# A graph network on one core: the ordering of the edges in one block, the four attention layers in one block, and the scatters divided anew

## The chip, the core and the metric

The kernel runs on one core of a Trainium2 chip. The metric is device microseconds for one execution, read as the median of several runs. The program is written engine by engine: TensorE (PE in the profile; PEld is its weight load), VectorE (DVE), ScalarE (ACT), GpSimd (POOL) and SyncE (SP) each have their own list of instructions, and they meet only at semaphores and at the ends of blocks. A `with nc.Block()` ends when all five engines have ended their part of it; no engine starts on the next block earlier.

## The reference, cut to what matters

There are 3125 nodes of 128 numbers and 50000 edges (src, dst, kind of 8). Four attention layers come first; three other graph layers follow, each with a residual and a layer norm.

```python
def gat_conv(x, src, dst, W, a_src, a_dst, bias):        # edges and one loop per node: 53125
    h = (x @ W).reshape(n, 4, 32)
    e = leaky_relu(alpha_src[src] + alpha_dst[dst], 0.2)  # alpha = einsum(h, a)
    ex = exp(e - segment_max(e, dst)[dst])
    out = segment_sum(h[src] * (ex / segment_sum(ex, dst)[dst]), dst)
    return out + bias
x = ln(x + gat4(relu(gat3(relu(gat2(relu(gat1(x))))))))
x = ln(x + relational(x))   # segment_sum over src of (x W_kind)[dst]; norm; self loop
x = ln(x + sage(x))         # mean over src of x[dst]
x = ln(x + mean_conv(x))    # mean over dst of x[src], x itself beside it
```

## The kernel before

A node is written as 25 groups (G) of 125 places (L). Edges are worked on in chunks of 128. For a segment sum the rows h[src] of a chunk are gathered from DRAM by one indirect DMA that POOL issues, DVE makes a one-hot matrix of the targets' places, and PE adds the product into the PSUM columns of the chunk's group. This needs the edges sorted by target group (448 chunks) and, for the later layers, sorted by source group too (416 chunks).

**The ordering** (lines 143 to 776) makes both orders on the core, in eleven blocks, one after the other:

- `read_edges` loads the edges (three DMAs of SP) and fills the DRAM list `by_source` with zeros (four DMAs of SP, waited for in the block).
- `place` ranks the edges by source group in four blocks: sums of one-hots (DVE, PE, ACT; POOL works out `group_points` beside it, the callback `beside`), starts of the groups (DVE), ranks (`pick`: POOL makes the starts, PE adds them up, DVE picks), and whole and lane.
- `target_rows` works out the row in `by_source` of each edge. `scatter` (line 193) writes 125 edges by one indirect DMA of POOL; 400 of them write all edges.
- `rank_in_columns` (DVE, ACT and PE) ranks edges within columns of 125. POOL issues scatters 0 to 149 in the same block.
- `segment_starts` (DVE almost alone) runs 25 groups through a scan of 400 columns and four operations that split the running sum into a whole part and a lane.
- `rank_all` looks the starts up by matmul, and DVE picks them.
- `permute` makes two one-hots for each of 400 columns on DVE (`lanes` of 128 columns times a value, `chunks` of 448 columns), and PE adds their products up into the sorted list. POOL issues scatters 150 to 299 (`EARLY` is 300) in the same block and waits until all have landed.

Then `load_attention` loads the attention weights, `prepare_attention` turns them, `transposed_lists` makes the masks of the sorted list, and `load` fetches x: four more blocks.

**An attention layer** (`attention_layer`, one block each) goes: PE turns y and multiplies it with W by groups of three (`turn`, `multiply`), ACT lifts, DVE takes the result into `k.h`, SP stores it to the DRAM table. POOL waits for the store (`stored`), and then issues 440 gathers (`sweep_gpsimd`, line 1168), 8 for a buffer, 28 buffers (`HELD`); a buffer is used again when its block has been swept. Meanwhile DVE and PE look up the scores (`lookup_*`) and work out the weights (`weights_*`). In the sweep DVE weighs each buffer when it has landed (line 1201) and PE adds it up (lines 1223 and 1232). After its gathers POOL issues 25 more scatters in each of the four layers (`LATER` is 25). The next layer begins on DVE with `total` (line 1294) and `norm`; after the fourth `attention_result` begins with `total`.

The other layers (from `load_others` on) gather in the same way with 416, 416 and 440 indirect DMAs.

Of the kernel before, what the change touches and what calls it, by code (L numbers as in the profile page):

```python
# [52 lines left out]
EARLY = 300  # L53
LATER = (CE - EARLY) // 4
# [80 lines left out]
def place_and_group(k, dve, slot, place, group):  # L135

    nc, ch = k.nc, k.dve_step
    ch(dve, nc.vector.tensor_scalar(place, slot, 1.0 / G, -0.48, ALU.mult, ALU.add))
    ch(dve, nc.vector.tensor_scalar(place, place, ROUND, -ROUND, ALU.add, ALU.add))
    ch(dve, nc.vector.scalar_tensor_tensor(group, place, -float(G), slot, ALU.mult, ALU.add))  # L140


def read_edges(k, src, dst, kind):

    nc = k.nc
    with nc.Block() as block:
        @block.sync
        def _(sp):
            sp.dma_start(k.raw[:, 0, :], src.rearrange("(p c) -> p c", p=LP)).then_inc(k.loaded.sem, 16)
# [29 lines left out]
def target_rows(k):  # L179

    nc = k.nc
    with nc.Block() as block:
        @block.vector
        def _(dve):
            ch = k.dve_step
            ch(dve, nc.vector.scalar_tensor_tensor(k.t0[0:LP, 0:CE], k.lane[0:LP, 0:CE], float(KS),
                                                   k.chunk[0:LP, 0:CE], ALU.mult, ALU.add))
            ch(dve, nc.vector.tensor_copy(k.row_of[:, :], k.t0[0:LP, 0:CE]))
            ch(dve, nc.vector.tensor_copy(k.late_row[:, :], k.row_of[:, EARLY:]))
            ch(dve, nc.vector.tensor_copy(k.late_pair[:, :, :], k.pair[:, EARLY:, :]))  # L190
# [10 lines left out]
def place(k, parts, cols, digits, width, padded, chunks, group_row, beside):  # L201
# [62 lines left out]
    with nc.Block() as block:  # L264
        @block.vector
# [72 lines left out]
    with nc.Block() as block:  # L338
        @block.vector
        def _(dve):  # L340
# [11 lines left out]
            for h in range(2):  # L352
                pick(dve, turns - 1, h)

# [13 lines left out]
        def _(pe):  # L368
            pe.sem_inc(k.pe_done.sem, 2)
            with pe.Fori(0, turns) as t:  # L370
                for h in range(2):
                    pe.wait_ge(k.dve_done.sem, 2 * t + (k.dve_done.base + h + 1))
                    pe.wait_ge(k.marks_ready.sem, 2 * t + (k.marks_ready.base + h + 1))
                    pe.wait_ge(k.pool_done.sem, 2 * pool_steps * t + (k.pool_done.base + pool_steps * (h + 1)))
# [9 lines left out]
                    last.then_inc(k.pe_done.sem, 1)  # L384
    k.marks_free.base += 2 + 2 * turns
# [15 lines left out]
def group_points(k, pool):  # L401
# [11 lines left out]
    for at, to in ((8.0, a), (16.0, b), (24.0, c)):  # L413
        ch(pool, nc.gpsimd.tensor_scalar(to, g, at, None, ALU.is_ge))
    join(r, a, b, ALU.add)
    scale(x, r, 1.0, 1.0)
    join(x, x, c, ALU.subtract)
    join(r, r, c, ALU.add)
    scale(r, r, -8.0, 0.0)
    join(r, r, g, ALU.add)  # L420
    scale(y, b, -2.0, 2.0)
    join(y, y, a, ALU.add)
    scale(z, a, -2.0, 3.0)
    join(z, z, b, ALU.add)
    join(z, z, c, ALU.add)
# [12 lines left out]
def rank_in_columns(k):  # L438


    nc = k.nc

    def turned(t):
        return k.ps[:, 512 * (t % 2):512 * (t % 2) + QUAD * LP]

    def counted(t):
        return k.ps[0:L, 512 * (2 + t % 2):512 * (2 + t % 2) + QUAD * G]

    def matched(t):
        return k.ps[0:LP, 512 * (4 + t % 2):512 * (4 + t % 2) + QUAD * LP]  # L450

    with nc.Block() as block:
        @block.gpsimd
        def _(pool):
            scatter(k, pool, k.row_of, k.pair, 0, EARLY // 2)

        @block.vector
        def _(dve):
            def mark(t):
                c = slice(QUAD * t, QUAD * (t + 1))  # L460
                if t >= 2:
                    dve.wait_ge(k.turned.sem, k.turned.at(t - 1))
                nc.vector.tensor_copy(k.at_place[t % 2][:, :, L:], k.point[:, c, :])
                nc.vector.tensor_tensor(k.at_place[t % 2][:, :, 0:L], col(k.dst_place[:, c], L),
                                        row(k.count16[0:LP, 0:L], QUAD), ALU.is_equal)
                nc.vector.tensor_tensor(k.in_group[t % 2][:, :, :], col(k.dst_group[:, c], G),
                                        row(k.count16[0:LP, 0:G], QUAD), ALU.is_equal).then_inc(k.marks_ready.sem, 1)

            def take(t):
                dve.wait_ge(k.turned.sem, k.turned.at(t + 1))  # L470
                nc.vector.tensor_copy(k.met[:, :, QUAD * t:QUAD * (t + 1)],
                                      counted(t).rearrange("l (c g) -> l g c", g=G)).then_inc(k.taken.sem, 1)

            mark(0)
            mark(1)
            for t in range(QUADS):
                take(t)
                if t + 2 < QUADS:
                    mark(t + 2)

        @block.scalar
        def _(act):
            def lift(t):
                act.wait_ge(k.turned.sem, k.turned.at(t + 1))
                nc.scalar.copy(flat(k.place_rows[:, QUAD * t:QUAD * (t + 1), :]), turned(t)).then_inc(k.lifted.sem, 1)

            def sift(t):
                act.wait_ge(k.matched.sem, k.matched.at(t + 1))
                if t >= 2:
                    act.wait_ge(k.summed.sem, k.summed.at(t - 1))  # L490
                nc.scalar.activation(k.earlier[t % 2][:, :], matched(t), ACT.Relu,
                                     bias=k.minus[0:LP, :]).then_inc(k.sifted.sem, 1)

            lift(0)
            for t in range(QUADS):
                if t + 1 < QUADS:
                    lift(t + 1)
                sift(t)

        @block.tensor  # L500
        def _(pe):
            def turn(t):
                pe.wait_ge(k.marks_ready.sem, k.marks_ready.at(t + 1))
                if t >= 2:
                    pe.wait_ge(k.lifted.sem, k.lifted.at(t - 1))
                    pe.wait_ge(k.taken.sem, k.taken.at(t - 1))
                for j in range(QUAD):
                    nc.tensor.matmul(turned(t)[:, LP * j:LP * (j + 1)], k.at_place[t % 2][:, j, :],
                                     k.ident16[0:LP, 0:LP], start=True, stop=True)
                    last = nc.tensor.matmul(counted(t)[:, G * j:G * (j + 1)], k.at_place[t % 2][:, j, 0:L],  # L510
                                            k.in_group[t % 2][:, j, :], start=True, stop=True)
                last.then_inc(k.turned.sem, 1)

            def match(t):
                pe.wait_ge(k.lifted.sem, k.lifted.at(t + 1))
                if t >= 2:
                    pe.wait_ge(k.sifted.sem, k.sifted.at(t - 1))
                nc.tensor.matmul(matched(t), k.ident16[0:LP, 0:LP], row(k.late16[0:LP, 0:LP], QUAD), start=True,
                                 stop=False, skip_group_check=True)
                for j in range(QUAD):  # L520
                    to = matched(t)[:, LP * j:LP * (j + 1)]
                    edge = k.place_rows[:, QUAD * t + j, :]
                    last = nc.tensor.matmul(to, edge, edge, start=False, stop=False, skip_group_check=True)
                last.then_inc(k.matched.sem, 1)

            def add(t):
                pe.wait_ge(k.sifted.sem, k.sifted.at(t + 1))
                for j in range(QUAD):
                    c = 3072 + QUAD * t + j
                    last = nc.tensor.matmul(k.ps[0:LP, c:c + 1], k.earlier[t % 2][:, LP * j:LP * (j + 1)],  # L530
                                            k.ones16[0:LP, 0:1], start=True, stop=True)
                last.then_inc(k.summed.sem, 1)

            turn(0)
            for t in range(QUADS):
                if t + 1 < QUADS:
                    turn(t + 1)
# [1431 lines left out]
```

## Time and profile before

| | |
|---|---|
| median of 3 runs | 5545.4 us (5541.36 to 5545.81) |
| the profiled execution | 5546.38 us; its span 5544.7 us |
| busy, share of the span | POOL 3525.3 us (64%), PE 2662.4 (48%), DVE 2464.3 (44%), PEld 2425.8 (44%), ACT 425.3 (8%) |
| mean granted clock of TensorE | 0.639 |

The span runs from the first to the last instruction of the program. Busy times overlap, since the engines run beside each other. A POOL line with DMA_INDIRECT is the making of one indirect DMA (a gather or a scatter) on POOL, not the transfer. "Idle before" is how long the engine had stood still before an instruction, and the arrow names what ended that. An arrow to an engine with a q (PEq L452) names an instruction of that engine's sequencer, here the meeting at the start of the block of that line; "issue" is time in which the engine waited for nothing that the profile shows.

### The profile page before, as it was taken

Reading aid. Unit: us, or ns where it says so; the run is one execution under the profiler, and the core shown is the slowest. Engines: PE = TensorE matmul, PEld = TensorE weight load, DVE = VectorE, ACT = ScalarE, POOL = GpSimd, SP = SyncE. Lnnn points to the kernel's source line nnn. Section 1 sums busy time; section 2 is a strip of 40 time slices with the busy share of each in tenths; the row PEclk is TensorE's granted clock in tenths of the full one; section 3 lists DMA queues with packets and bytes.
Section 4 is the critical chain, followed back from the end, with each engine's and each line's share of the span. In section 5 each row is a group of like instructions: output and inputs, shape, how many; then the busy total and the mean of one; then the engine's idle time right before and its main releaser. Section 6 shows DMA issues by size and latency. Waiting matters only on the chain. (4 is left out here: it accounts for less than half of the span.)

```text
span 5544.7 us, 65061 instructions
## 1 busy us (share of the span) xinstructions
PE 2662.4 (48%) x20860; PEld 2425.8 (44%) x20861; DVE 2464.3 (44%) x3609; ACT 425.3 (8%) x753; POOL 3525.3 (64%) x3514
## 2 busy tenths in 40 slices
PE   4702553645354643645445542356662333446664
PEld 2601213644353543635444542146661333346664
DVE  6639994873168622874258622411114111321113
ACT  1700000011000210011000210000000000100001
POOL 6740572777767776777767776047772777357772
PEclk9855775677566966678566865655555555655555
DMA  0000002411243113511233112221111111211111
GB/s 8 3 1 0 2 2 75 123 48 53 42 116 83 53 53 54 137 50 54 52 91 100 52 53 33 74 71 53 53 53 30 53 53 53 28 47 53 53 53 28
DMA packets 159367, 290.23 MB, mean 52 GB/s; under 512 B 64458, under 2 KB 90024, under 8 KB 158914
## 3 DMA queue, kind: packets, MB, share of 16 engines
q0 software_dynamic: 109824, 199.76, 17.2%
q1 hardware_dynamic: 49340, 87.69, 4.4%
q8 instruction: 136, 2.23, 0.2%
q14 instruction: 67, 0.55, 0.0%
HBM read 261.73 MB, written 25.06 MB: 52 GB/s over the span
## 5 line engine op out<-in xcount | busy, mean ns | idle before, releaser
L1168 POOL DMA_INDIRECT held<-table,tsrc x1760 | 1744.5, 991 | 689.0 <-issue 534.2
L1223 PE MATMUL ps<-rows_of,member 128*125 128x128 f32 x2544 | 854.6, 468 | 672.3 <-DMA rows_of<-table,sdst 332.1
L1223 PEld LDWEIGHTS ps<-rows_of,member 128*125 128x125 f32 x2544 | 638.7, 328 | 697.7 <-issue 697.7
L1223 PE MATMUL ps<-held,member 128*125 128x128 f32 x3520 | 599.9, 339 | 652.9 <-DVE held L1201 489.2
L1223 PEld LDWEIGHTS ps<-held,member 128*125 128x125 f32 x3520 | 549.1, 245 | 674.6 <-issue 674.6
L1168 POOL DMA_INDIRECT rows_of<-table_rel,skind x416 | 392.5, 944 | 341.6 <-ACTq L1263 215.1
L196 POOL DMA_INDIRECT by_source<-pair,row_of x300 | 374.8, 1249 | 345.4 <-ACTq L699 230.0
L1511 PE MATMUL ps<-scores_src,y 125*128 125x100 bf16 x5376 | 441.8, 250 | 278.7 <-DVE y L1456 278.7
L1168 POOL DMA_INDIRECT rows_of<-table,tsrc x440 | 415.1, 943 | 247.6 <-issue 133.8
L1201 DVE TENSOR_TENSOR held<-held,ps 128x1024 f32<-128x1024 f32 (+2 forms) x228 | 269.0, 1180 | 623.9 <-DMA held<-table,tsrc 623.9
L1195 DVE TENSOR_TENSOR member<-sloc,ps 128x1000 f32<-128x1000 f16 (+1 forms) x108 | 124.9, 1158 | 922.0 <-PE ps L1226 462.4
L1168 POOL DMA_INDIRECT rows_of<-table,sdst x416 | 392.5, 944 | 216.6 <-issue 126.5
L1511 PEld LDWEIGHTS ps<-scores_src,y 125*128 125x128 bf16 x5376 | 398.8, 120 | 292.9 <-issue 292.9
L1226 PEld LDWEIGHTS ps<-one,member 128*125 128x125 f32 x1712 | 468.5, 334 | 0.0
L1226 PE MATMUL ps<-one,member 128*125 128x1 f32 x1712 | 361.4, 280 | 0.0
L1513 PE MATMUL ps<-scores_own,y 125*128 x1792 | 349.5, 198 | 0.0
L1195 DVE TENSOR_TENSOR member<-tloc,ps 128x1000 f32<-128x1000 f16 (+2 forms) x228 | 263.9, 1157 | 185.1 <-PE ps L1232 183.9
L1243 ACT CAST member<-member 128x1000 bf16<-128x1000 f32 (+2 forms) x228 | 227.1, 996 | 1158.0 <-DVE member L1195 1158.0
L1195 DVE TENSOR_TENSOR member<-tself_last,ps 128x1000 f32<-128x1000 f16 (+2 forms) x57 | 66.0, 1160 | 487.9 <-PE ps L1226 487.9
L1513 PEld LDWEIGHTS ps<-scores_own,y 125*128 125x128 bf16 x1792 | 231.1, 129 | 0.0
L1470 DVE TENSOR_TENSOR share<-ps,member 128x1600 f32<-128x1600 f32 x112 | 204.4, 1825 | 11.9
L1478 DVE TENSOR_REDUCE score<-share 128x1600 f32 (+1 forms) x112 | 202.6, 1809 | 0.0
(385 smaller groups left out, 3478.7 us busy)
## 6 DMA issues: line engine op xcount, KB each, us to landing
h<-place_list SPq DMA_DIRECT2D x112, 500.0 KB
held<-table,tsrc POOLq DMA_INDIRECT x1760, 2.5
table_rel<-stage SPq DMA_DIRECT2D x50, 250.0 KB
rows_of<-table,tsrc POOLq DMA_INDIRECT x440, 2.5
rows_of<-table_rel,skind POOLq DMA_INDIRECT x416, 2.5
rows_of<-table,sdst POOLq DMA_INDIRECT x416, 2.5
table<-h SPq DMA_DIRECT2D x32, 187.5 KB
by_source<-pair,row_of POOLq DMA_INDIRECT x300, 2.6
```

Source lines behind the costliest of these rows:

```text
L196: k.nc.gpsimd.indirect_dma_start(k.by_source, bass.IndirectOffsetOnAxis(ap=rows[:, c:c + 1], axis=0), pairs[:, c, :], None).then_inc(k.sca ...
L1168: nc.gpsimd.indirect_dma_start(rows[n % slots][:, b * D:(b + 1) * D], None, table, bass.IndirectOffsetOnAxis(ap=index[:, i + b:i + b + 1], ...
L1195: nc.vector.tensor_tensor(k.member[n % 2][:, 0:size, :], col(label[:, i], L), row(digits, size), ALU.is_equal).then_inc(k.marks_ready.sem, 1)
L1201: nc.vector.tensor_tensor(x, x, col(k.ps[:, at:at + size * HEADS], C), ALU.mult).then_inc(k.weighed.sem, 1)
L1223: last = nc.tensor.matmul(k.ps[0:L, bass.ds(to_acc[b], D)], one, rows[n % slots][:, b * D:(b + 1) * D], start=False, stop=False, skip_grou ...
L1226: last = nc.tensor.matmul(k.ps[0:L, bass.ds(to_sum[b], 1)], one, k.one32[:, 0:1], start=False, stop=False, skip_group_check=True)
L1243: nc.scalar.copy(k.member16[n % 2][:, 0:size, :], k.member[n % 2][:, 0:size, :]).then_inc(k.halved.sem, 1)
L1470: nc.vector.tensor_tensor(k.candidates.rearrange("p b (e g) -> p b e g", e=HEADS), got[:, :, 0:G * HEADS].rearrange("p b (e g) -> p b e g" ...
L1478: nc.vector.tensor_reduce(k.score_src[:, chunks, :], k.candidates.rearrange("p b (e g) -> p b e g", e=HEADS), AX.X, ALU.add).then_inc(k.lo ...
L1511: nc.tensor.matmul(k.ps[:, to:to + G * HEADS], hot, k.scores_src[:, n, :], start=(n == 0), stop=(n == 2))
L1513: last = nc.tensor.matmul(k.ps[:, to + G * HEADS:to + G * HEADS + 3 * HEADS], hot, k.scores_own[:, bass.ds(at[b], 3 * HEADS)], start=True, ...
```

## The change

`EARLY` becomes 325, `LATER` (400 - 325) / 3 = 25: 325 scatters go with the ordering, and 25 follow the gathers of each of the first three layers. From `target_rows` to `permute` the ordering is one block, `order_targets`; the four attention layers are one block. The weights of attention and x are loaded in `read_edges`; the first layer's product, its table and its scores are made in the third block of `place`; the masks (`lists_*`, formerly `transposed_lists`) stand at the head of the first layer, and its gathers wait for nothing but the block. `group_points` is cut into two parts. The scan of `segment_starts` goes by pieces of four groups, with a rounding on ACT and one subtraction on DVE in place of four operations. In `permute` ACT makes 5 of 8 lanes by Square and Relu, DVE makes the other 3 by one operation, and the value moves from `lanes` into `chunks`.

```diff
-EARLY = 300
-LATER = (CE - EARLY) // 4
+EARLY = 325
+LATER = (CE - EARLY) // 3
...
+            for to, what in first_loads(k, p):
+                sp.dma_start(to, what).then_inc(k.weights_in.sem, 16)
             for n in range(4):
                 sp.dma_start(k.by_source.rearrange("(p c) v -> p (c v)", p=P)[:, n * KS // 2:(n + 1) * KS // 2],
...
+    ch(dve, nc.vector.tensor_copy(k.row_of[:, :], k.t0[0:LP, 0:CE]))
+    dve.sem_inc(k.rows_known.sem, 1)
...
+            scores_in_parts(k, k.h_first, k.scores_first, lambda ins: k.dve_step(dve, ins))
+
+        @block.sync
+        def _(sp):
+            first_sync(k, sp)
+
+        @block.scalar
+        def _(act):
+            first_scalar(k, act)
...
                     last.then_inc(k.pe_done.sem, 1)
+                    first_tensor(k, pe, 2 * t + h)
...
+    def rest(n):
+        g = piece(n)
+        dve.wait_ge(k.rounded.sem, k.rounded.at(n + 1))
+        ch(dve, nc.vector.tensor_tensor(k.met[:, g, :], k.running[n % 2][:, 0:g.stop - g.start, 0:CE], k.met_high[:, g, :], ALU.subtract))
...
+            last = k.nc.tensor.matmul(found_bank(k, t)[:, 2 * G * b:2 * G * (b + 1)], k.place_rows[0:L, B * t + b, :],
+                                      k.begins[:, :, :, B * t + b], start=True, stop=True)
...
+        nc.vector.tensor_tensor(k.to_lane[t % 2][0:LP, SQUARED:, :], col(k.lane[0:LP, B * t + SQUARED:B * (t + 1)], P),
+                                row(k.count16[0:LP, 0:P], B - SQUARED), ALU.is_equal)
+        for b in range(B):
+            c = slice(B * t + b, B * t + b + 1)
+            last = chunks(k.to_chunk[t % 2][0:LP, b, :], LP, k.chunk[0:LP, c], k.va[:, c])
...
+        for b in range(SQUARED):
+            c = slice(B * t + b, B * t + b + 1)
+            last = nc.scalar.activation(k.squares[:, b, :], k.count16[0:LP, 0:P], ACT.Square, bias=k.t0[0:LP, c])
+        last.then_inc(k.squared.sem, 1)
+        act.wait_ge(k.squared.sem, k.squared.at(2 * t + 1))
...
+        nc.scalar.activation(flat(k.to_lane[t % 2][0:LP, 0:SQUARED, :]), flat(k.squares), ACT.Relu,
+                             bias=k.ones[0:LP, 0:1], scale=-1.0).then_inc(k.squared.sem, 1)
...
         @block.gpsimd
         def _(pool):
-            scatter(k, pool, k.row_of, k.pair, 0, EARLY // 2)
+            pool.wait_ge(k.rows_known.sem, k.rows_known.at(1))
+            scatter(k, pool, k.row_of, k.pair, 0, EARLY)
+
+            pool.wait_ge(k.scattered.sem, k.scattered.at(16 * EARLY))
 
         @block.vector
         def _(dve):
...
+            target_rows(k, dve)
+            rank_vector(k, dve)
+            starts_vector(k, dve)
+            look_vector(k, dve)
+            permute_vector(k, dve)
...
+    place(k, LP, CMID, G, 26, True, KS, k.sgroup, lambda pool: group_points(k, pool, 0),
+          lambda pool: (group_points(k, pool, 1), heads_apart(k, pool)))
+    order_targets(k)
...
+    pool.wait_ge(k.weights_in.sem, k.weights_in.at(16 * LOADS))
+    for i in range(4):
+        for n in range(2):
+            last = nc.gpsimd.tensor_scalar(k.a_wide[:, i, n, :], k.own, k.a_col[:, 2 * i + n:2 * i + n + 1], None,
+                                           ALU.mult)
...
+    if i:
+        pool.wait_ge(k.stored.sem, k.stored.at(16 * TRIOS))
+    else:
+        lists_gpsimd(k, pool)
+    sweep_gpsimd(k, pool, k.held, k.table, k.tsrc, GAT)
+    if i < 3:
+        scatter(k, pool, k.late_row, k.late_pair, LATER * i, LATER * (i + 1))
+    else:
+        pool.wait_ge(k.scattered.sem, k.scattered.at(16 * CE))
...
+    if i:
+        dve.wait_ge(k.swept.sem, k.swept.at(0))
+        total(k, lambda ins: ch(dve, ins))
...
+    else:
+        lists_vector(k, dve)
+        dve.sem_inc(k.scored.sem, 1)
+    lookup_vector(k, dve, LOOK)
+    weights_vector(k, dve)
+    sweep_vector(k, dve, k.held, k.tloc, GAT, True)
...
+        for i in range(4):
+            program(k, engine, i)
+            attention_over(k, i)
```

New functions that this calls: `first_loads` is the 17 loads of bias, b_col (3), w_gat (4), a_col (8) and x. `first_tensor` puts into each of the 16 steps of the ranks at most one `turn` (3 transposes) and one `multiply` (3 matmuls); its first two steps turn the weights. `first_scalar` lifts and takes, `first_sync` stores the table. In `starts_vector` a piece of 4 groups is 4 scans and one `rest`, with ACT's rounding (`starts_scalar`) between them. `heads_apart` is two affine selects and the eight products shown, `lists_gpsimd` a memset, an iota and an affine select. `every_layer` is the loop at the end of the excerpt, which each engine runs by itself.

## Rows read from the trace of the kernel before

**Rows 1.** Waits up to 860 us: line <- what ended it: us, times, longest.

```profile
POOL by_source L196 <- ACTq L699: 230.0, 1, 230.0
DVE many L562 <- PEq L452: 127.9, 1, 127.9
```

**Rows 2.** Windows: stretch, length, busy PE, PEld, DVE, ACT, POOL, clock, DMA, GB/s.

```profile
19.80:55.00 35.20, 12.49 (x416) 11.59 (x416) 19.15 (x16) 12.31 (x24) 32.33 (x29) 1.00 0.00 0
65.50:120.00 54.50, 30.19 (x96) 19.26 (x96) 45.20 (x48) 0.00 (x0) 49.06 (x32) 1.00 0.00 0
126.00:241.00 115.00, 113.45 (x1700) 104.23 (x1700) 104.96 (x400) 106.89 (x200) 89.97 (x71) 1.00 0.08 4
366.60:513.00 146.40, 3.23 (x10) 1.39 (x10) 137.36 (x175) 0.00 (x0) 0.00 (x0) 0.50 0.00 0
513.00:592.80 79.80, 52.18 (x400) 46.32 (x400) 74.60 (x164) 0.00 (x0) 0.00 (x0) 0.50 0.00 1
592.80:840.00 247.20, 126.51 (x453) 43.87 (x453) 235.12 (x884) 0.00 (x0) 190.31 (x150) 0.79 0.08 2
```

**Rows 3.** POOL groups, windows 126.7:241, 241:363.6, 660:800, 1494:1531.2; busy, mean | idle.

```profile
L196 POOL DMA_INDIRECT by_source<-pair,row_of x71 | 90.8, 1278 | 35.8 <-issue 24.3 <-SPq L452 11.5
L196 POOL DMA_INDIRECT by_source<-pair,row_of x80 | 94.9, 1186 | 28.4 <-issue 28.4
L196 POOL DMA_INDIRECT by_source<-pair,row_of x84 | 111.3, 1325 | 29.7 <-issue 29.7
L196 POOL DMA_INDIRECT by_source<-late_pair,late_row x25 | 29.7, 1189 | 7.6 <-issue 7.6
```

**Rows 4.** POOL groups in the windows 1098:1166 and 1166.7:1494, same columns.

```profile
L1168 POOL DMA_INDIRECT held<-table,tsrc x45 | 55.7, 1237 | 13.7 <-issue 13.7
L1168 POOL DMA_INDIRECT held<-table,tsrc x263 | 249.6, 949 | 80.2 <-issue 79.8 <-PE ps L1232 0.3
```

**Rows 5.** Timeline, end of the first attention layer: start, us, engine, instruction.

```profile
1492.83 0.94 POOL L1168 DMA_INDIRECT held<-table,tsrc  x1 [0.30 <-issue]
1502.34 0.32 PE L1232 MATMUL ps<-share,member 128*125 128x12 bf16 x2
1536.77 0.47 DVE L1294 TENSOR_REDUCE r<-ps 125x100 f32<-125x300 f32 x1 [35.68 <-PEq L1318]
1559.86 0.97 POOL L1168 DMA_INDIRECT held<-table,tsrc  x1 [28.75 <-DMA table<-h]
```

**Rows 6.** Timeline of the first 125 us and of 834 to 924 us.

```profile
7.32 1.93 SPq L154 DMA_DIRECT2D by_source<-zeros  x4
...
40.18 1.67 POOL L427 TENSOR_SCALAR place_rows<-place_rows 125x400 f32<-125x400 f32 x1
...
122.66 0.37 DVE L188 CAST row_of<-t 125x400 int32<-125x400 f32 x1
...
834.29 1.18 POOL L196 DMA_INDIRECT by_source<-pair,row_of  x1 [0.30 <-issue]
840.02 0.36 SPq L809 DMA_DIRECT2D bias_gat<-in_L_gnn_b_dram  x1
...
847.05 0.43 SPq L809 DMA_DIRECT2D a_col<-in_L_gnn_ad_dram  x1
...
884.36 0.30 SPq L809 DMA_DIRECT2D y<-in_x_dram  x1
902.09 1.48 PE L1403 MATMUL ps<-ident,y 125*128 125x125 f32 x6 [25.28 <-PEq L805]
...
924.03 1.04 POOL L1168 DMA_INDIRECT held<-table,tsrc  x1 [66.38 <-DMA table<-h]
```

**Rows 7.** Groups: DVE 381.6:507, DVE 592.8:804, ACT of the whole span.

```profile
L588 DVE TENSOR_TENSOR_SCAN picked<-ones,many,met 125x400 f32<-125x400 f32 x25 | 26.3, 1052 | 0.9
L697 DVE TENSOR_SCALAR place_rows<-count,chunk 125x448 f16<-125x448 f16 x400 | 154.3, 386 | 0.0
L258 ACT ACT_TABLE_LOAD x8 | 10.3, 1283 | 29.5 <-PE ps L249 29.5
```

More of the change, by code:

```diff
@@ L132, in split, with read_edges @@
     ch(dve, nc.vector.scalar_tensor_tensor(local, group, -float(L), node, ALU.mult, ALU.add))
[L135 to L143, printed above, removed]
+def read_edges(k, p):
     nc = k.nc
@@ L198, in scatter, with place @@
             None).then_inc(k.scattered.sem, 16)
-def place(k, parts, cols, digits, width, padded, chunks, group_row, beside):
+def place(k, parts, cols, digits, width, padded, chunks, group_row, beside, between):
     nc = k.nc
@@ L264, in place, with _ @@
     with nc.Block() as block:
+        @block.gpsimd
+        def _(pool):
+            between(pool)
         @block.vector
@@ new lines, in rank_scalar, with lift, sift @@
+def rank_scalar(k, act):
+    nc = k.nc
+    def lift(t):
+        act.wait_ge(k.turned.sem, k.turned.at(t + 1))
+        nc.scalar.copy(flat(k.place_rows[:, QUAD * t:QUAD * (t + 1), :]), turned_bank(k, t)).then_inc(k.lifted.sem, 1)
+    def sift(t):
+        act.wait_ge(k.matched.sem, k.matched.at(t + 1))
+        if t >= 2:
+            act.wait_ge(k.summed.sem, k.summed.at(t - 1))
+        nc.scalar.activation(k.earlier[t % 2][:, :], matched_bank(k, t), ACT.Relu,
+                             bias=k.minus[0:LP, :]).then_inc(k.sifted.sem, 1)
+    lift(0)
+    for t in range(QUADS):
+        if t + 1 < QUADS:
+            lift(t + 1)
+        sift(t)
@@ L494, in _ @@
[L494 to L498, printed above, removed]
+            rank_scalar(k, act)
+            starts_scalar(k, act)
+            permute_scalar(k, act)
         @block.tensor
         def _(pe):
[L502 to L537, printed above, removed]
-                match(t)
-                if t:
-                    add(t - 1)
@@ L541, in _ @@
-            add(QUADS - 1)
+            rank_tensor(k, pe)
+            starts_tensor(k, pe)
+            look_tensor(k, pe)
+            permute_tensor(k, pe)
+    k.stored.base += 32
     k.marks_ready.base += QUADS
@@ L759, in order_edges @@
-def order_edges(k):
-    nc = k.nc
-    place(k, LP, CMID, G, 26, True, KS, k.sgroup, lambda pool: group_points(k, pool))
-    target_rows(k)
-    with nc.Block() as block:
-        @block.sync
-        def _(sp):
-            for n in (TO_ACC, TO_COUNT):
-                sp.dma_start(k.sgroup_list[n:n + 1, :], k.sgroup[32 * n:32 * n + 1, :]).then_inc(k.stored.sem, 16)
-            sp.wait_ge(k.stored.sem, k.stored.at(32))
-    k.stored.base += 32
-    rank_in_columns(k)
-    segment_starts(k)
-    rank_all(k)
-    permute(k)
+    k.dve_done.base += 4
@@ L892, in prepare_others, with first_sync, first_over @@
+def first_sync(k, sp):
+    table = k.table.rearrange("(l g) f -> l g f", l=L)
+    for q in range(TRIOS):
+        sp.wait_ge(k.taken.sem, k.taken.at(q + 1))
+        sp.dma_start(table[:, trio(q), :], k.h_first[:, trio(q), 0:D]).then_inc(k.stored.sem, 16)
+    sp.wait_ge(k.stored.sem, k.stored.at(16 * TRIOS))
+def first_over(k):
+    k.turned.base += 2 + TRIOS
+    k.lifted.base += 2 + TRIOS
+    k.multiplied.base += TRIOS
+    k.taken.base += TRIOS
+    k.stored.base += 16 * TRIOS
 def prepare_others(k):
@@ L1039, in transposed_lists @@
-    k.stored.base += 32
-    k.dve_done.base += 8
-    k.pe_done.base += 5
-    k.pool_done.base += 2
+    ch = k.dve_step
+    small = [k.small[0:ROWS, n:n + 1] for n in range(5)]
+    ch(dve, nc.vector.memset(k.one32[:, :], 1.0))
+    dve.sem_inc(k.listed.sem, 1)
+    dve.wait_ge(k.spread.sem, k.spread.at(1))
+    ch(dve, nc.vector.tensor_copy(k.place_row, k.ps[0:ROWS, 512:1024]))
+    dve.sem_inc(k.listed.sem, 1)
+    one = k.ones_again[0:ROWS, 0:RL]
+    ch(dve, nc.vector.tensor_scalar(k.begun, marked, 0.0, None, ALU.is_gt))
@@ new lines, in lists_vector @@
+    ch(dve, nc.vector.tensor_reduce(small[2], k.begun, AX.X, ALU.max))
+    ch(dve, nc.vector.tensor_copy(small[3], k.filled[:, RL - 1:RL]))
+    dve.wait_ge(k.spread.sem, k.spread.at(2))
+    ch(dve, nc.vector.tensor_copy(last[:, RL - 1:RL], k.ps[0:ROWS, 1536:1537]))
+    ch(dve, nc.vector.tensor_reduce(small[0], first[:, :], AX.X, ALU.max))
+    ch(dve, nc.vector.tensor_reduce(small[1], last, AX.X, ALU.max))
+    dve.sem_inc(k.listed.sem, 1)
+    ch(dve, nc.vector.tensor_tensor_scan(k.begun, one, k.begun, 0.0, ALU.mult, ALU.max))
@@ new lines, in attention_scalar @@
+def attention_scalar(k, act, i):
+    nc = k.nc
+    for q in range(TRIOS if i else 0):
+        act.wait_ge(k.turned.sem, k.turned.at(q + 1))
+        if q >= 2:
+            act.wait_ge(k.multiplied.sem, k.multiplied.at(q - 1))
+        nc.scalar.activation(k.xt[q % 2][:, 0:L * trio_size(q)], turned(k, q)[:, 0:L * trio_size(q)], ACT.Relu,
+                             bias=k.b_col[:, i - 1:i]).then_inc(k.lifted.sem, 1)
+    act.wait_ge(k.dve_done.sem, k.dve_done.at(3))
+    for n in range(2):
+        last = nc.scalar.activation(k.s_tmp[n], k.s_tmp[n], ACT.Exp)
+    last.then_inc(k.act_done.sem, 1)
+    sweep_scalar(k, act, GAT)
```

1159 lines of the change are left out of this document (619 added, 540 removed).

## The prediction

> **What bounds the kernel now.** I read the waits first. In the ordering POOL stands still 230.0 us until the block of `permute` begins, and DVE 127.9 us until the block of `segment_starts` begins [rows 1]. Neither waits for data of the other: the scatters need only `row_of`, which DVE has written by 123 us [rows 6], and the starts need only ranks that PE ends at 241 us. The ends of blocks put the two queues one behind the other. The windows say the same: from 366.6 to 592.8 us POOL is at 0.00, and DVE has a gap before that [rows 2]. Then I read POOL's groups for the pace of an indirect DMA (busy and idle, by count): a scatter takes (90.8 + 24.3) / 71 = 1.62 us beside the ranks, 1.54 with DVE still, 1.68 beside `permute`, 1.49 behind a layer [rows 3]; a gather takes 1.25 in the sweep [rows 4]. Last the timeline at a layer's end: gathers go without a gap to 1493.8, PE ends the sweep at 1502.66, DVE begins the next layer only at 1536.77, and the next gather goes at 1559.86 [rows 5]. In between POOL makes 25 scatters. So an attention layer is bound by its 440 indirect DMAs, and between layers by the scatters and then the front of the next layer, one after the other.
>
> **Start of the span, up to the first scatter.** This is where the change costs.
> - `read_edges`: the 17 new loads stand on SP's queue ahead of the zeros, which the block waits for. Sixteen small ones take 840.02 to 847.5, 7.5 us of issuing; x alone takes 884.36 to 902.09, 17.7 us [rows 6]. The zeros, now issued from 7.32 on, have landed when the block ends at 19.8 [rows 2, 6]. Afterwards: 7.3 + 7.5 + 17.7 = 32.5, and behind x the zeros 4.7 more (128 x 416 x 8 bytes are 0.43 MB, at the rate of x's 1.6 MB in 17.7 us): 37. That is +17. If the zeros overtook x, their issuing would end at 17.1 and their landing come near 22: +3. I take +17, since both go through one queue in order.
> - First block of `place`, 19.8 to 55.0, in which DVE is busy 19.2 us and POOL 32.3, with `group_points` [rows 2]. The part that stays ends where L427 starts, at 40.18 [rows 6]; with 2 to 3 us for ACT's last copy and the meeting that is -12.
> - Second block: 55.0 to 65.5 now, 10.5 us of DVE and PE [rows 2]. POOL now has the other 14.3 us of `group_points` (40.18 to 54.5), and some 2 us of `heads_apart` (its weights have landed). That is +6.
> - Third block: POOL 49.1 and DVE 45.2 of 54.5 us, PE 30.2 [rows 2]. PE gets 25 transposes and 25 matmuls. Their like, with the scores and the store of the table behind them, filled 902.09 to 924.03, 21.9 us [rows 6]; scores and store may be 10 of these, so PE's part on the path is between 0 and 12. Spread over 16 steps of 3.1 us in which PE works 1.9, they fit nearly: I take +5. DVE's scores, 10 short operations behind the picks, add 4 (between 1 and 5).
> - Then the scatters begin behind `row_of` and not a block later: 123.0 instead of 126.8.
> First scatter: 123 + 17 - 12 + 6 + 5 + 4 = 143 us (bounds 121 and 156).
>
> **The ordering's block.** POOL has 325 scatters in a row. DVE's side beside them: ranks 115 us, in which PE is busy 113.5, unchanged [rows 2]; starts 57 us (25 scans at 1.05 = 26.3 [rows 7], the reduction and small steps of before some 19, 10000 columns of subtraction some 11) instead of 146.4; lookup 65 us (PE's 52.2 is a floor, and one DVE operation of three goes) instead of 79.8; `permute` 150 us: 8 `chunks` at 0.26 to 0.39 us [rows 7] and one operation of 384 columns, 3 us a turn for 50 turns; 26 us for the 25 groups and the end. That side ends at 143 + 413 = 556.
> POOL by the paces above: beside the ranks 71 in 115 us; beside starts and lookup 79 in 122 us at 1.54; beside `permute` 89 in 150 us at 1.68; the other 86 at 1.54 in 132. Sum 519 us, to 662. So POOL sets the end, DVE's side has 106 us of cover, and what I mis-size there costs nothing until it is used up. Bounds: 325 at 1.49 is 485, at 1.68 it is 546. A scatter beside scans is not in this trace. The nearest row is gathers beside the scans of the weights, 1.54 against 1.25 [rows 4]; that ratio over 57 us adds 11 us. I stay at 1.54 and keep the 11, up to the 57 of a POOL that makes nothing beside the starts.
> The end of the block took 835.5 to 840.0 (landing and meeting) [rows 6], so 4.5, and `lists_gpsimd` 1.5: first gather at 668, where it stood at 924.03. The loads, weights, x and the first product that lay between (840 to 924) are gone from the path. **-256.**
> The Trainium skill has a rule against this part (SBUF — State Buffer, section "SBUF: two separate sides"): a DVE operation in a two-port mode, or with two SBUF inputs against a GpSimd operation that reads SBUF, holds the shared port for its whole length, and descriptors cannot be written meanwhile. The trace agrees in kind and not in size: beside the f16 operations of `permute`, with which DVE is busy 235 of 247 us [rows 2], a scatter grows from 1.54 to 1.68 only [rows 3]. By the row the sum stands; by the rule the scans would shut POOL out, which is the third rival.
>
> **The layers.** Layer 0: `lists_vector` (27 us) now lies beside gathers. The sweep starts some 265 us after the first gather, and 28 buffers are 224 gathers, 290 us at 1.3: no stall. Some slower gathers: +1.5.
> Ends of layers 0 to 2: 25 scatters at 1.49 go from 1494.07 to 1531.4; beside them DVE begins at 1502.7 and the front takes 1559.86 - 1536.77 = 23.1, so the table is stored at 1526 [rows 3, 5]. The later is POOL's: the next gather goes at 1531.4, not 1559.86. What was late is the front; what is late next is the scatters, by 5 us. 3 x 28.5 = **-85.5**, at worst 3 x 24 if the scatters go at 1.68 beside the front.
> End of layer 3: no scatters. DVE begins 0.7 us behind PE and not 34.1 (the pattern of [rows 5]): **-33.5**.
> Behind the attention layers nothing changes.
>
> **Sum.** -256 + 1.5 - 85.5 - 33.5 = -373.5, from the profiled execution's 5546.4 (span 5544.7 and 1.7 around it; the median of the runs shown is 5545.4): **5173 us**. Its own range is 5130 to 5215: early, first scatter at 121 and 1.54 all through (-40); late, 156, the 11 and the 13.5 (+38).
>
> **Rivals.**
> 1. *The front of the next layer stays behind the scatters.* DVE's `norm` and the table's stores compete with 25 scatters' transfers. For it: they never ran together. Against it: POOL's work needs none of DVE's. All 85.5 stay: 5259. Chance 0.06.
> 2. *ACT becomes the bound of `permute`.* Each turn changes from Square to Relu and back. A table load takes 1.28 us and about 1 us of standing still before it [rows 7]; two a turn and 2.5 us of work are 7.1, 357 us for 50 turns, DVE's side ends at 763, 101 late: 5274. Against it: Relu and copies alternated 100 times in the ranks, and the eight loads of the span shown are elsewhere [rows 7]. The Trainium skill (ScalarE: Activation LUTs, "Table sets: the hidden batching unit") has cheap functions in every set and a load only for a change of set; it does not name Square among them. Chance 0.07.
> 3. *The scans shut POOL out.* The starts' 57 us yield no scatter: 37 more at 1.54 remain at the end, 57 us: 5230. For it [rows 4], against it the ranks, where DVE's two-input operations left 1.62. Chance 0.10.
> 4. *Slower than before.* ACT loads a table before each of its six activations a turn: 6 x 2.3 + 2.5 = 16.3 us, 815 us for `permute`; DVE's side ends at 1221, 559 late: 5732. It decides from 12.5 us a turn on (3 us, and 373 + 106 spread over 50). For it: the loop of L258 loaded in each pass [rows 7]; against it the 100 passes of the ranks. Chance 0.03.
>
> The forecast has 0.74. The range for 8 in 10 is 5120 to 5260: the forecast, the third and the first rival. About 0.2% (11 us) is what a measurement of this kernel can tell from no change. Faster by more are the forecast and rivals 1 to 3: 0.97, of which I give 0.01 to no change, for what no row shows; slower is the fourth, 0.03.
>
> **What would show it.** First scatter at 143; 325 scatters without a gap over 0.1 ms; DVE's end of `permute` 60 us or more before POOL's; a first gather near 668; 37 to 39 us between the last gather of a layer and the next layer's first; `total` beside scatters. It is wrong if POOL waits in the ordering, if ACT shows table loads in `permute`, or if a layer's gathers stop for a buffer.

## The result and the profile after

The changed kernel takes 5174.1 us (median of 4 runs, 5172.8 to 5178.5) against 5545.6 (4 runs, 5541.4 to 5546.7): a ratio of 0.933, 95% interval 0.932 to 0.935. The forecast was 5173. The profiled execution spans 5173.3 us (before 5544.7), so 371.4 us are to be found.

The waits up to 860 us (line <- what ended it: us, times, longest) have lost the two long ones of [rows 1]:

```profile
DVE one L1167 <- PEq L828: 118.0, 1, 118.0
POOL by_source L188 <- issue: 116.4, 324, 3.1
```

POOL waits for no engine during 325 scatters; the 116.4 us are the 0.3 to 0.4 us between two of them. It is now DVE that has ended early and stands still for 118.0 us until the ordering's block ends. The windows (columns as in [rows 2]) are the first three stages of `place`, then ranks, starts, lookup, the turns of `permute`, and the stretch in which only POOL works:

```profile
35.30:57.90 22.60, 12.50 (x416) 11.59 (x416) 19.15 (x16) 12.31 (x24) 19.16 (x14) 1.00 0.00 0
57.90:75.80 17.90, 1.78 (x4) 0.24 (x4) 11.76 (x21) 0.00 (x0) 15.71 (x25) 1.00 0.00 0
75.80:130.00 54.20, 34.37 (x183) 28.61 (x183) 45.33 (x49) 9.25 (x23) 49.05 (x32) 0.84 0.11 30
137.90:244.50 106.60, 105.48 (x1687) 97.64 (x1687) 104.65 (x400) 103.74 (x199) 83.87 (x66) 0.97 0.09 4
246.60:302.00 55.40, 3.23 (x10) 1.39 (x10) 52.58 (x64) 9.67 (x7) 44.23 (x31) 0.53 0.07 1
302.00:358.20 56.20, 54.23 (x402) 46.35 (x402) 53.22 (x102) 0.00 (x0) 43.14 (x37) 0.50 0.08 2
358.20:519.80 161.60, 84.51 (x392) 35.40 (x392) 161.15 (x455) 119.86 (x300) 125.48 (x100) 0.97 0.08 2
546.00:650.00 104.00, 0.00 (x0) 0.00 (x0) 0.00 (x0) 0.00 (x0) 79.51 (x68) 0.50 0.08 1
```

POOL is busy in every one of them from 137.9 us on, where [rows 2] have two zeros. Its groups (busy, mean | idle before) beside ranks, starts, lookup, the turns of `permute`, and beside nothing give the paces 1.62 (without the 12.3 us before the first), 1.83, 1.58, 1.61 and 1.55 us:

```profile
L188 POOL DMA_INDIRECT by_source<-pair,row_of x67 | 85.4, 1274 | 35.2 <-issue 22.9 <-DVEq L180 12.3
L188 POOL DMA_INDIRECT by_source<-pair,row_of x31 | 45.1, 1455 | 11.5 <-issue 11.5
L188 POOL DMA_INDIRECT by_source<-pair,row_of x38 | 46.5, 1223 | 13.6 <-issue 13.6
L188 POOL DMA_INDIRECT by_source<-pair,row_of x100 | 125.5, 1255 | 35.1 <-issue 35.1
L188 POOL DMA_INDIRECT by_source<-pair,row_of x68 | 80.7, 1187 | 24.8 <-issue 24.8
```

The timeline at the loads, at both ends of the scatters, at the end of the first layer and of the fourth (start, us, engine, instruction):

```profile
15.68 15.88 SPq L149 DMA_DIRECT2D by_source<-zeros  x4
...
137.60 1.41 POOL L188 DMA_INDIRECT by_source<-pair,row_of  x1 [12.32 <-DVEq L180]
...
659.61 1.19 POOL L188 DMA_INDIRECT by_source<-pair,row_of  x1 [0.30 <-issue]
...
664.82 1.04 POOL L1350 DMA_INDIRECT held<-table,tsrc  x1 [0.17 <-issue]
...
1236.80 0.94 POOL L1350 DMA_INDIRECT held<-table,tsrc  x1 [0.30 <-issue]
1238.05 1.21 POOL L188 DMA_INDIRECT by_source<-late_pair,late_row  x1 [0.30 <-issue]
...
1246.33 0.32 PE L1414 MATMUL ps<-share,member 128*125 128x12 bf16 x2
...
1246.69 0.47 DVE L1476 TENSOR_REDUCE r<-ps 125x100 f32<-125x300 f32 x1 [1.61 <-PE ps L1414]
...
1252.55 17.98 SPq L1519 DMA_DIRECT2D table<-h  x9
...
1273.90 1.19 POOL L188 DMA_INDIRECT by_source<-late_pair,late_row  x1 [0.30 <-issue]
1275.40 0.98 POOL L1350 DMA_INDIRECT held<-table,tsrc  x1 [0.30 <-issue]
...
3077.88 0.47 DVE L1476 TENSOR_REDUCE r<-ps 125x100 f32<-125x300 f32 x1 [4.46 <-PEq L1928]
```

The reader should hold 1246.69 beside [rows 5]: DVE begins `total` 0.04 us behind PE's last matmul of the sweep and not 34.1 us, while POOL is at the sixth of its 25 scatters; the next gather follows the last scatter by 0.30 us.

### The profile page after: what moved, and what is told of

Read it like the earlier page. It is cut to its first block and busy times, and to the rows that moved or that the text cites. A ratio compares the mean times of both kernels' runs of the same rounds, so it can differ in the third digit from the quotient of the medians.

```text
span 5173.3 us, 64774 instructions
## 1 busy us (share of the span) xinstructions
PE 2629.4 (51%) x20860; PEld 2418.8 (47%) x20861; DVE 2304.3 (45%) x3069; ACT 557.6 (11%) x1074; POOL 3537.5 (68%) x3522
## 5 line engine op out<-in xcount | busy, mean ns | idle before, releaser
L1719 PE MATMUL ps<-scores_src,y 125*128 125x100 bf16 x5376 | 453.5, 253 | 278.4 <-DVE y L1664 278.4
L188 POOL DMA_INDIRECT by_source<-pair,row_of x325 | 406.8, 1252 | 128.7 <-issue 116.4
```

Source lines behind the costliest of these rows:

```text
L188: k.nc.gpsimd.indirect_dma_start(k.by_source, bass.IndirectOffsetOnAxis(ap=rows[:, c:c + 1], axis=0), pairs[:, c, :], None).then_inc(k.sca ...
L1719: nc.tensor.matmul(k.ps[:, to:to + G * HEADS], hot, k.scores_src[:, n, :], start=(n == 0), stop=(n == 2))
```

## Experiments

Times of layers and blocks, and what a kernel adds to the span, are compared between profiled executions. The first four kernels ran together, then the three with more work on DVE and the first with scatters where POOL rests, and then the longer operations and the last kernel; the kernel before took 5538.7, 5540.9 and 5542.1 us beside them, against 5545.6 above. So a difference of a few microseconds between two totals shows nothing, and the readings rest on where in the profile the time went.

**The zeros ahead of the loads.**

```diff
-            for to, what in first_loads(k, p):
-                sp.dma_start(to, what).then_inc(k.weights_in.sem, 16)
             for n in range(4):
                 sp.dma_start(k.by_source.rearrange("(p c) v -> p (c v)", p=P)[:, n * KS // 2:(n + 1) * KS // 2],
                              k.zeros[:, 0:KS].bitcast(F32)).then_inc(k.stored.sem, 16)
+            for to, what in first_loads(k, p):
+                sp.dma_start(to, what).then_inc(k.weights_in.sem, 16)
```

> One thing is moved: SP issues the four DMAs of zeros ahead of the 17 new loads, not behind them. Theory: SP's queue is in order and the zeros waited behind x; with them first they land near 17 us, SP has issued its loads by about 18 us, and the first block ends with DVE's last operation at 19.6 us, not at 35.3. x lands near 36 us, long before its first product at about 82 - 15 = 67 us. Everything behind it moves up by 15.5 us: first scatter 122, first gather 649, 5158.5 us. Rival: the 15.9 us that SP spends on issuing the zeros are the zeros' own and not x's; then SP issues the loads only from 23 us on and the block ends near 31 us: first scatter 133, 5170 us.

5156.3 us (5 runs, 5153.0 to 5165.6), span 5156.6: 16.7 us less. First scatter 122.0, first gather 650.4, which is 14.4 us earlier; the other 2.3 us lie in stretches that the edit doesn't touch. SP now issues the zeros in 1.83 us, and the 15.88 shown above were x's place in the queue ahead of them:

```profile
7.33 1.83 SPq L147 DMA_DIRECT2D by_source<-zeros  x4
...
2476.69 0.97 POOL L1350 DMA_INDIRECT held<-table,tsrc  x1 [0.77 <-DMA table<-h]
```

The theory stands. The second line is the first gather of the fourth layer: here it waited 0.77 us for the table. The scatters and the front of the next layer end almost together.

**The layers in a block each.** The one block around `every_layer` becomes four, with `attention_over` after each.

> The four attention layers stand in a block each again; nothing else is changed, so the fourth layer still has no scatters. Theory: after each of the first three layers DVE begins total only when the 25 scatters are out, and the next gather waits for the front of the layer: 37.7 us between two layers' gathers become 66 us, three times 28.5 is +85.5 us, 5260 us; the fourth layer's end doesn't move. Rival: beside the scatters the front of the next layer has become much slower than it was alone, so that the single block saves less than the front's length; then the gap grows to 50 us or less, +37 us or less, 5211 us at most.

5262.2 us (4 runs, 5258.0 to 5265.2), span 5263.3: +90.0. At the first layer's end:

```profile
1281.03 0.47 DVE L1476 TENSOR_REDUCE r<-ps 125x100 f32<-125x300 f32 x1 [35.53 <-PEq L1920]
1286.88 14.41 SPq L1519 DMA_DIRECT2D table<-h  x9
1305.22 0.98 POOL L1350 DMA_INDIRECT held<-table,tsrc  x1 [29.85 <-DMA table<-h]
```

The three waits for the table are 88.9 us together: the theory's 85.5 and 3.4 more. The rival, that the front had become slow, has something in it: alone SP issues the nine stores in 14.4 us (13.3 in the kernel before), beside the scatters in 18.0.

**POOL and DVE meet in the ordering.**

```diff
-            scatter(k, pool, k.row_of, k.pair, 0, EARLY)
+            scatter(k, pool, k.row_of, k.pair, 0, EARLY // 2)
+            pool.sem_inc(k.half_sent.sem, 1)
+            pool.wait_ge(k.looked_up.sem, k.looked_up.at(1))
+            scatter(k, pool, k.row_of, k.pair, EARLY // 2, EARLY)
...
+            dve.wait_ge(k.half_sent.sem, k.half_sent.at(1))
             starts_vector(k, dve)
             look_vector(k, dve)
+            dve.sem_inc(k.looked_up.sem, 1)
```

> In the ordering POOL and DVE meet twice, as blocks made them: DVE begins the starts only when POOL has issued 162 of the 325 scatters, and POOL issues the other 163 only when DVE has ended the lookup. All operations stay the same. Theory: the 115 us of starts and lookup no longer lie beside scatters; POOL stands still from about 396 to 510 us, and gets back some 10 us because no scatter lies beside the scans: first gather near 770 instead of 665, +105 us, 5279 us. Rival: what the ordering gained it gained by pace, because permute now leaves POOL more room (DVE does less, ACT does the rest), and not by lying beside each other; then the 163 scatters go faster than 1.62 us, the stall is made up, and the first gather comes before 705: at most +40 us, 5214 us.

5273.6 us (4 runs, 5272.0 to 5275.5), first gather 762.8: +98.0 there, +100 in the span. The two waits of the kernel before are back (waits up to 800 us, and POOL's second half):

```profile
DVE many L588 <- POOLq L839: 139.8, 1, 139.8
POOL by_source L188 <- DVEq L852: 106.8, 1, 106.8
```

```profile
L188 POOL DMA_INDIRECT by_source<-pair,row_of x163 | 200.8, 1232 | 164.4 <-DVEq L852 106.8 <-issue 57.6
```

(200.8 + 57.6) / 163 = 1.59 us: the pace makes up for nothing. It is lying beside each other that pays, 98 us for these two meetings alone.

**Fewer scatters in the ordering, more behind the layers.** `EARLY = 250`, which makes `LATER` 50.

> EARLY is 250, so 250 scatters go with the ordering and 50, not 25, behind each of the first three layers. Theory: in the ordering POOL ends 75 x 1.57 = 118 us earlier, at 543, and then DVE's side, which ended at 545.7, sets the end of the block: first gather near 551 instead of 665, -114 us. Each layer's end gets 25 more scatters at 1.48 us: +111 us. Sum -3, 5171 us: DVE's cover of 115 us is used up to the last microsecond, and the place of a scatter is nearly indifferent as long as POOL has nothing else to do. Rival: DVE's side ended at 545.7 only beside slow scatters, or 50 scatters at a layer's end run beside the lookups of the next layer at 1.8 us each: then layers cost +160 us and the sum is +45, 5219 us.

5177.8 us (4 runs, 5171.4 to 5184.8), span 5169.7. POOL's last scatter and DVE's last operation of the ordering now lie side by side, and the first gather follows at 549.5:

```profile
543.93 1.19 POOL L188 DMA_INDIRECT by_source<-pair,row_of  x1 [0.30 <-issue]
...
545.35 0.62 DVE L778 COPY mark<-ps 128x448 f32<-128x448 f32 x1
...
549.49 1.04 POOL L1350 DMA_INDIRECT held<-table,tsrc  x1 [0.17 <-issue]
```

-115.3 in the ordering. The gaps between two layers' gathers grew from 37.7 to 78.3, 78.2 and 79.5 us, +123 and not +111, since 50 scatters went at 1.55 us; the gathers themselves took 7 less. The last gather comes 1.0 us later than in the changed kernel. The theory stands: DVE's cover was 115 us, and the place of a scatter is indifferent where POOL works anyway. By their runs the two kernels can't be told apart.

**More work on DVE beside the scatters.** Three kernels put operations behind `permute`, where DVE stood still; their output is used by nothing.

```diff
+    for n in range(100):
+        ch(dve, nc.vector.tensor_tensor_scan(k.running[0][:, n % 4, 1:CE + 1], k.ones[0:L, 0:CE], k.met[:, n % G, :],
+                                             k.many[:, 0:1], ALU.mult, ALU.add))
...
+    for n in range(300):
+        c = slice(n, n + 1)
+        ch(dve, chunks(k.to_chunk[n % 2][0:LP, n % B, :], LP, k.chunk[0:LP, c], k.va[:, c]))
...
+    for n in range(180):
+        ch(dve, nc.vector.tensor_tensor(k.running[0][:, n % 4, 0:CE], k.running[0][:, n % 4, 0:CE],
+                                        k.running[1][:, n % 4, 0:CE], ALU.subtract))
```

> 100 more scans of 400 columns are put behind permute on DVE (their output is not used), where DVE stood still and the scatters went at 1.55 us on average, 1.49 in the median. Theory: a scan holds POOL back while it makes descriptors, as read beside the starts (1.85 us, 1.88 in the median): in the 105 us about 57 scatters instead of 68, the block's end 17 to 20 us later, 5192 us. Rival 1: the scatters were slow beside the starts because of ACT, PE or the transfers; then the pace stays 1.5, the scans lie in DVE's cover and the time doesn't move (5174). Rival 2: the port is held for the whole length of a scan; then nearly no scatter is made in 105 us, +90 us or more.

One run, 5206.5 us; first gather 697.5, +32.7. The direction is the theory's, its size is not, and neither rival held: the pace is 2.17 us, steadily.

> As the run with the scans, but with 300 of the f16 one-hot operations of permute (448 columns, one input tensor, 0.36 to 0.39 us) instead. Theory: these cost a scatter little, as beside permute (1.61 on average, 1.56 in the median): 65 scatters instead of 68 in the 105 us, +4 us, 5178 us. Rival: a two-port mode shuts descriptors out for its whole length; DVE is busy all the time, so nearly no scatter is made, +90 us or more.

One run, 5212.6 us; first gather 700.8. POOL ended as the theory says, its last scatter at 665.7, 4.9 us later. But DVE ended later still, at 699.2, and so set the end: 222 operations took 114 us while POOL issued, and 77 took 33 us afterwards, 0.51 against 0.43 us each. I had not thought that DVE could be the one that pays. There were also too many operations for the theory to be seen in the total: 300 at 0.43 us are 129 us from 550.7 on and would have ended near 680, behind POOL, without any stretching (an estimate); the other 19 us are the stretching.

> As the run with the scans, but with 180 f32 subtractions of 400 columns that read two tensors of SBUF (0.57 us each). Theory: what slows a scatter beside the scans is the second input, which the scan has too; then the pace is 1.85 as beside the scans, +17 to +20 us. Rival: it is the scan itself (its serial feedback), and two inputs cost as little as the f16 operations: 1.6 us, +4 us.

One run, 5199.3 us; first gather 684.8, +20.0, at 1.83 us: as in the theory, so the scan's feedback is not needed for it. Whether it is the second input or the f32 type that makes these differ from the f16 operations, no run separates. One stretch of each, timeline (DVE's line is a run of operations with its length):

```profile
559.87 6.49 DVE L780 TENSOR_TENSOR_SCAN ranks<-ones,many,begins 125x400 f32<-125x400 f32 x6
560.05 1.87 POOL L188 DMA_INDIRECT by_source<-pair,row_of  x1 [0.30 <-issue]
562.22 1.87 POOL L188 DMA_INDIRECT by_source<-pair,row_of  x1 [0.30 <-issue]
```

```profile
599.68 4.65 DVE L749 TENSOR_SCALAR place_rows<-count,ranks,va 125x448 f16<-125x448 f16 x9
599.87 1.26 POOL L188 DMA_INDIRECT by_source<-pair,row_of  x1 [0.30 <-issue]
601.44 1.26 POOL L188 DMA_INDIRECT by_source<-pair,row_of  x1 [0.30 <-issue]
```

```profile
599.75 6.68 DVE L780 TENSOR_TENSOR ranks<-ranks 125x400 f32<-125x400 f32 x11
599.86 1.52 POOL L188 DMA_INDIRECT by_source<-pair,row_of  x1 [0.30 <-issue]
601.69 1.53 POOL L188 DMA_INDIRECT by_source<-pair,row_of  x1 [0.31 <-issue]
```

2.17 us are two scans (6.49 + 0.03, by 6, is 1.087), 1.83 three subtractions (0.610 each). That gave a new theory, which the next run was made to break.

**Longer operations.** 38 subtractions of 1000 columns and then 25 of 1600 in the place of the 180.

> As the run with 180 subtractions behind permute, but with 38 subtractions of 1000 columns (1.16 us, one each 1.19 us by the slope between 576 ns for 400 columns and 1179 ns for 1024) and then 25 of 1600 columns (1.74, one each 1.77 us). Theory: beside two-input operations that follow each other at once, a scatter takes the next whole number of DVE operations above its own 1.49 us: it was 2 scans of 1.087 (2.174 us), 3 subtractions of 0.610 (1.831 us). So 2 x 1.19 = 2.38 us beside the 1000 columns, and 1 x 1.77 = 1.77 us beside the 1600, faster beside the longer operation. Rival: the loss is a share of DVE's busy time, 1.83 us beside both; or it grows with the operation's length, over 2.4 us beside the 1600.

One run, 5206.3 us. Beside 1000 and beside 1600 columns:

```profile
559.35 7.37 DVE L782 TENSOR_TENSOR ranks<-ranks 125x1000 f32<-125x1000 f32 x6
560.69 2.16 POOL L188 DMA_INDIRECT by_source<-pair,row_of  x1 [0.31 <-issue]
563.15 2.16 POOL L188 DMA_INDIRECT by_source<-pair,row_of  x1 [0.30 <-issue]
...
609.39 7.41 DVE L782 TENSOR_TENSOR ranks<-ranks 125x1600 f32<-125x1600 f32 x4
610.72 1.56 POOL L188 DMA_INDIRECT by_source<-pair,row_of  x1 [0.30 <-issue]
612.58 1.55 POOL L188 DMA_INDIRECT by_source<-pair,row_of  x1 [0.30 <-issue]
```

One each 2.47 us, two operations of 1.234; one each 1.86 us, one operation of 1.860. The operations are 4 and 5% longer than I worked out, the whole numbers are those of the theory, and a longer operation made the scatters faster. Both rivals fail.

**Scatters where POOL rests.**

```diff
-EARLY = 325
-LATER = (CE - EARLY) // 3
+EARLY = 250
+LATER = 25
+SHARES_OF = (8, 5, 17, 7)
...
+                act.wait_ge(k.scattered.sem, k.scattered.at(16 * CE))
+                act.dma_start(k.sorted_pair[:, :, :], k.by_source.rearrange("(p c) v -> p c v", p=P)).then_inc(
+                    k.loaded.sem, 16)
```

> A version meant to be faster. The zeros go ahead of the loads; the first layer's scores go behind row_of; EARLY is 250, 25 scatters follow each of the first three layers, and 75 go where POOL stood still, between the last layer's gathers and the next gathers (8 in the layer's block, 5 beside the result, 17 beside the loads, 7 beside the weights, 38 beside the products); by_source is loaded by ACT in the products' block and its lists are made at the end of it. Theory: -15.5 for the zeros, -4 for the scores, -115 in the ordering (DVE's side becomes its bound), -5.5 for the lists, nothing added, since POOL had 221 us of rest there: 5034 us. Rival: 38 scatters slow down the 110 us of stores of the table beside them, as 25 scatters stretched the issue of a layer's nine stores from 13.3 to 18.0 us: +7 us for 38, 5041 us, and if the 68 other loads suffer too, up to +25 us, 5059 us.

5059.8 us (5 runs, 5056.2 to 5070.4), 0.914 of before (0.912 to 0.915): the fastest so far, and 26 us short of the theory. First gather 531.0, as reckoned with DVE's end at 529.3. The loss lies behind the attention layers: from the last gather to the next layer's first 238.5 us, where it had been 221.5 and the lists' 5.5 us should have gone from it:

```profile
2937.42 1.19 POOL L195 DMA_INDIRECT by_source<-late_pair,late_row  x1 [0.30 <-issue]
...
2946.80 0.47 DVE L1498 TENSOR_REDUCE r<-ps 125x100 f32<-125x300 f32 x1 [12.70 <-PEq L1952]
...
3033.49 119.88 SPq L1319 DMA_DIRECT2D table_rel<-stage  x50
```

The block of the layers ended 8 us behind POOL's last scatter (`total` 20.2 us behind the last gather, not 12.7), the next one some 4 us late, and the stores of the table took 119.9 us of issuing against 109.7, as in the rival.

> As the version with 75 scatters behind the last layer, but none of them in the last layer's block nor beside its result, where a block's end came 8 and 4 us later with scatters in it: 18 beside the loads, 6 beside the weights, 7 beside the first norm, 44 beside the products. Theory: these 12 us come back and the products' block gets 6 more scatters at 0.28 us of longer stores: -10 us, 5050 us. Rival: the end of a block waits for the scatters' descriptors wherever they are, so the same 12 us go to the blocks of loads, weights and norm: 5060 us, no change.

5053.6 us (5 runs, 5049.8 to 5059.5), 0.912 of before (0.911 to 0.913), the fastest of all kernels here and 2.3% below the changed one by their medians. `total` is 12.0 us behind the last gather again, and the stores take 122.8 us: 231.7 us in all, 6.8 less than in the version before. The 12 us did come back, as in the theory: `total` is 8.2 us nearer to the last gather, and SP's loads begin 8.8 us behind `total` and not 12.7. The stores took 2.9 us of it, and 2.3 us were lost in the blocks between, to which the rival would have sent all 12. The medians of the two versions differ by 6 us and their runs overlap, so that order rests on the profiles.

## Why the prediction was right, step by step

| step | forecast, us | measured, us |
|---|---|---|
| `read_edges` | +17 | +15.5 (19.8 to 35.3) |
| first and second block of `place` | -12, +6 | -12.6, +7.4 |
| PE's products in the third block | +5 | -0.5 (54.0 against 54.5) |
| scores | +4 | +4.0 |
| first scatter | at 143 | at 137.6 |
| 325 scatters | 519, to 662 | 523.2, to 660.8 |
| DVE's side ends | at 556 | at 545.7 |
| first gather | at 668: -256 | at 664.8: -259.2 |
| gathers of the four layers | +1.5 | +7.8 |
| ends of layers 0 to 2 | -85.5 | -86.7 (37.7, 37.6, 37.6 against 66.1, 67.4, 66.0) |
| end of layer 3 | -33.5 | -31.9 |
| behind | 0 | -1.5 |
| sum | -373.5 | -371.5 |

- *The two queues lay one behind the other, and one block puts them beside each other.* Shown: the meetings of the third experiment cost 98 us, and the waits of [rows 1] return with them. The wait of POOL is then 106.8 us and not the 230.0 of [rows 1], since starts and lookup are 111.6 us long where they were 226.2. That shortening has no run of its own. An estimate from the windows: with starts and lookup as long as before (114.6 us more) and `permute` too (592.8 to 804 for its 400 columns, 49.6 us more), DVE's side would have ended some 49 us behind POOL's and not 115 us ahead of it. So 45 to 50 of the 259 us needed the shorter DVE side as well as the one block.
- *The zeros wait behind x.* Shown by the first experiment. The 17 us were a cost that the change need not have had.
- *The third block.* PE's 50 small products lay wholly in the gaps of the picks; I took the middle of 0 to 12, and it was the lower end.
- *POOL sets the ordering's end.* Shown by the fourth experiment from the other side: 115 us fewer on POOL, and DVE's end is met. Within the sum two sizes were off and nearly made up for each other: 31 scatters beside the starts went at 1.83, not 1.54 (+9), and those beside `permute` and its groups at 1.61, not 1.68 (about -6). Of the 11 us that I kept for the scans as a bound, 9 were spent. (The late bound of the first scatter was added up wrongly: the terms' own upper ends give 151, not 156.)
- *The scatters are late next at a layer's end, by 5 us.* The order was right, the margin not: the table's nine stores were issued in 18.0 us beside the scatters, against 13.3 alone, and in two kernels here the gather waited 0.8 and 0.9 us for the table. The 25 scatters and the front are in balance; fewer behind a layer would gain nothing.
- *Rivals.* The front didn't stay behind the scatters (second experiment). In `permute` ACT loads no table: its groups there are 250 Squares and 50 Relus, and no load stands between the one at 57 us and the norm at 3154:

```profile
L789 ACT ACTIVATE place_rows<-count,ranks 125x128 f16<-125x128 f16 x250 | 78.5, 389 | 61.5 <-DVEq L720 59.9
L794 ACT ACTIVATE place_rows<-place_rows,ones 125x640 f16<-125x640 f16 x50 | 41.4, 828 | 34.7 <-PE ps L809 34.6
```

  That rules out the second and the fourth rival. The scans slowed POOL down and did not shut it out, not even 100 of them in a row.

That the sum came out within 2 us is luck: the first gather was 3 us early, the gathers of the layers 6 us late, and the ends of the layers off by up to 1.6 us with both signs. The mechanisms are what the runs bear out.

What stays open: the 7.8 us of slower gathers (569.9 us a layer before, 572.9, 572.2, 572.5 and 569.9 after) have no experiment. The first layer took 570.7 to 573.1 us in the changed kernel and in all those of the experiments; the others took 569.2 to 572.7, not the same layers each time, so a part of it changes from one profiled execution to the next.

## What to carry to other kernels

Look for the queue that is hardly ever done and count its items: here POOL's indirect DMAs, at 1.3 and 1.5 us each, and every change is worth what it lets that queue start earlier or rest less. Moving its items about within stretches in which it works gains nothing (fourth experiment); moving them into stretches in which it rests gained over 90 us more (115 in the ordering, less some 22 that came back behind the layers). And what a block waits for goes ahead of what it doesn't on a queue in order.

## What the hardware did that I had not expected

Beside DVE operations that follow each other without a gap and read two tensors of SBUF, a scatter, 1.49 us by itself, takes the next whole number of DVE operations: 3 x 0.610, 2 x 1.087, 2 x 1.234, 1 x 1.860. Its worst factor here is 1.65 (beside 1.23 us), and beside longer ones it falls. The Trainium skill (SBUF — State Buffer, section "SBUF: two separate sides") describes the port that DVE and GpSimd share as an exclusive lock which is held for an instruction and then let go, so that the other is blocked until its end; a DVE operation with two SBUF inputs takes it only against a GpSimd operation that reads SBUF. The whole numbers agree with that, though no row shows by itself that the issue of a scatter reads SBUF; what I took from it in the third rival, that operations in a row leave POOL nothing, doesn't follow, and the runs refute it.

Beside one reduction with a single input (10.57 us, at 246.65 in the changed kernel) the scatters kept 1.49 us.

Beside f16 operations with one tensor it is DVE that pays. POOL goes at 1.57 instead of 1.49 us, again three operations, and about one of the three is stretched (ns min/median/max, in the 114 us beside scatters and in the 33 us after them):

```profile
L749 DVE TENSOR_SCALAR place_rows<-count,ranks,va x222: 394/397/768, 550.7 to 664.7; 125x448 f16<-125x448 f16 x111
...
L749 DVE TENSOR_SCALAR place_rows<-count,ranks,va x77: 394/396/398, 665.8 to 698.8; 125x448 f16<-125x448 f16 x77
```

The 222 were busy for 106.0 us, 17.8 more than 222 x 0.397, beside 71 scatters: 0.25 us for each. So a stretch of DVE that is timed by itself gets longer when scatters are put beside it: the `chunks` of `permute`, the same operation, took 0.417 us on average, where they were forecast at 0.26 to 0.39. (Of these two [rows 7] shows the 0.386; the 0.26 stands in no row.)
